# Three routers computed in column groups, and the first layer's scores in row groups, in a four-layer attention and feed-forward kernel

## What was changed

- The first attention layer's scores are four matmuls, one for each head, with 32 rows of the context and 32 rows of XNT in the same row group, each into a bank of its own (banks 0 to 3, one buffer). The masking of XNT goes. The causal mask is put in by a GpSimd select in place of an addition, the values are loaded by DMA straight to where they are used, the square for the RMS norm is on ScalarE, and the stages are spread over more turns.
- The block of the gates' chain and the block of the loop become one block; the loop is written out in full (head=B).
- The three routers have the weights as the stationary operand, padded to 32 columns, and 4 batches of XNT (512 columns) as the moving operand, in four column groups for 16 batches. The logits come out transposed, are copied to SBUF (one half by ScalarE, the other by VectorE) and turned back by TensorE, in two halves. This is how the gates of the input phase are computed already (`columns_of_batches`, `of_tokens`, `in_turn`).
- The PSUM banks are slices of one tensor.

```diff
@@ first attention layer
+        norm = NextNorm(nc, m, R, R.bank[7][:, 128:256], sums=R.token_sums)
+        ct, mb, mbm, dT, cT = m.sb("ct", 2, P), *(m.sb(n, 2, NH * P) for n in ("mb", "mbm", "dT", "cT"))
...
+        scores_at = R.psum[:, 0:NH, 0:P]
...
         with nc.Block() as block:
             @block.sync
             def _(sp):
+                def load(u, d, g):
+                    wait(sp, s_sc, NH * (u - 1))
+                    if u >= 2:
+                        load_context(u, d)
+                    wait(sp, s_mbm, u - 1)
...
+                    sp.dma_start(mb[:, d, :], src.partition_broadcast(P)).then_inc(s_mb[d], 16)
+                    if u >= 2:
+                        wait(sp, s_hp, u - 1)
+                        load_values(u, d)
+
+                sp.wait_ge(s_ones, 1)
+                for d in range(2):
+                    load_context(d, d)
+                    load_values(d, d)
                 sp.wait_ge(s_dve, 8)
                 sp.dma_start(scratch.ap().rearrange("b (h t) -> (b h) t", h=NH), maxT[:, :]).then_inc(s_scr, 16)
                 sp.wait_ge(s_scr, 16)
...
+                run_ticks(sp, B, 1, [(load, 0)], head=B)
...
+                def hide_future(u, d, g):
+                    pool.wait_ge(s_mb[d], pair_count(u, d))
+                    wait(pool, s_dT, u - 1)
+                    nc.gpsimd.affine_select(out=by_head(mbm[:, d, :]), in_=by_head(mb[:, d, :]), compare_op=ALU.is_ge,
+                                            fill=1e30, base=0, pattern=[[0, NH], [1, P]], channel_multiplier=-1) \
+                        .then_inc(s_mbm, 1)
...
+                run_ticks(pool, B, 1, [(hide_future, 0), (root, 3), (lambda u, d, g: norm.root(pool, u, d), 4),
+                                       (scale_heads, 2)], head=B)
...
+                def weigh(u, d, g):
+                    dve.wait_ge(s_sc, NH * (u + 1))
+                    dve.wait_ge(s_dT, u + 1)
+                    wait(dve, s_hp, u - 1)
+                    V.scalar_tensor_tensor(out=by_head(cT[:, d, :]), in0=scores_at, scalar=INV,
+                                           in1=by_head(dT[:, d, :]), op0=ALU.mult, op1=ALU.mult).then_inc(s_cT, 1)
...
-                    link(nc.vector.tensor_tensor(sq[:, d, :], hn[:, d, :], hn[:, d, :], ALU.mult))
...
+                run_ticks(dve, B, 1, [(weigh, 1), (mean_square, 3), (heads, 2), (residual, 4),
+                                      (lambda u, d, g: norm.normalise(dve, u, d), 5)], head=B)
...
                 def scores(u, d, g):
-                    inputs(pe, u, d)
-                    pe.wait_ge(s_qm, u + 1)
-                    wait(pe, s_cT, u - 1)
-                    nc.tensor.matmul(R.bank[d][:, 0:NH * P], ct[:, d, :], qm[:, d, :], start=True, stop=True) \
-                        .then_inc(s_sc, 1)
+                    pe.wait_ge(s_ct[d], pair_count(u, d))
+                    wait(pe, s_cT, u)
+                    for h in range(NH):
+                        r = slice(HD * h, HD * h + HD)
+                        nc.tensor.matmul(R.bank[h][:, 0:P], ct[r, d, :], R.XNT[r, u, :], start=True, stop=True) \
+                            .then_inc(s_sc, 1)
...
-                def mask_q(u, d, g):
-
-                    wait(act, s_sc, u - 1)
-                    for h in range(NH):
-                        ins = nc.scalar.activation(qm[:, d, h * P:(h + 1) * P], row(R.XNT, u), ACT.Identity,
-                                                   scale=R.head_of4[:, h, 0:1])
-                    ins.then_inc(s_qm, 1)
...
+                def square(u, d, g):
+                    act.wait_ge(s_hn, u + 1)
+                    wait(act, s_squares, u - 1)
+                    nc.scalar.activation(sq[:, d, :], hn[:, d, :], ACT.Square).then_inc(s_sq, 1)
...
@@ sorted feed-forward layer
-                for b in range(B):
-                    mm = T.matmul(R.bank[6][:, b * E:(b + 1) * E], R.XNT[:, b, :], wr[:, :], start=True, stop=True)
-                mm.then_inc(s_pe, 1)
-                turn_rows(4, B // 4)
+                for r in range(2):
+                    columns_of_batches(T, R, R.bank[2 + r], r, wr).then_inc(s_pe, 1)
+                turn_rows(4, 5)
+                for r in range(2):
+                    pe.wait_ge(s_copied[r], 1)
+                    for i in range(4):
+                        mm = T.transpose(R.bank[6 + r][:, i * P:(i + 1) * P], logitsT[:, r, i * P:(i + 1) * P],
+                                         R.ident[:, :])
+                    mm.then_inc(s_logits, 1)
+                turn_rows(5, B // 4)
...
@@ gated feed-forward layers
-                for b in range(B):
-                    mm = T.matmul(R.bank[7][:, b * E:(b + 1) * E], R.XNT[:, b, :], W["router"][:, :], start=True,
-                                  stop=True)
-                mm.then_inc(s_logits, 1)
+                for r in range(2):
+                    columns_of_batches(T, R, R.bank[4 + r], r, W["router"]).then_inc(s_logits, 1)
+                for r in range(2):
+                    pe.wait_ge(s_copied[r], 1)
+                    for i in range(4):
+                        mm = T.transpose(R.bank[6 + r][:, i * P:(i + 1) * P], logitsT[:, r, i * P:(i + 1) * P],
+                                         R.ident[:, :])
+                    mm.then_inc(s_turned, 1)
...
                 act.wait_ge(s_logits, 1)
-                nc.scalar.activation(score[:, :, :].rearrange("p b e -> p (b e)"), R.bank[7][:, :], ACT.Sigmoid) \
-                    .then_inc(s_score, 1)
+                nc.scalar.activation(logitsT[:, 0, :], R.bank[4][:, :], ACT.Identity).then_inc(s_copied[0], 1)
+                for r in range(2):
+                    act.wait_ge(s_turned, r + 1)
+                    nc.scalar.activation(in_turn(score[:, 16 * r:16 * r + 16, :]), of_tokens(R.bank[6 + r], E),
+                                         ACT.Sigmoid).then_inc(s_score, 1)
...
                 for n, (half, w) in enumerate(((gate_half, W["gate"]), (up_half, W["up"]))):
+                    if n == 1:
+                        dve.wait_ge(s_logits, 2)
+                        V.tensor_copy(logitsT[:, 1, :], R.bank[5][:, :]).then_inc(s_copied[1], 1)
                     dve.wait_ge(s_high, n + 1)
                     V.tensor_tensor(half[1][:, :], w[:, :], half[0][:, :].bitcast(F32), ALU.subtract) \
                         .then_inc(s_split, 1)
```

More of the change, by code:

```diff
@@ L108, in wait_alone, with columns_of_batches, of_tokens, in_turn @@
         dve.memset(R.carrier[:, :], 0.0)
+def columns_of_batches(T, R, bank, r, w, first=True, last=True, x=None):
+    x = R.XNT if x is None else x
+    for j in range(4):
+        b = 16 * r + 4 * j
+        mm = T.matmul(bank[32 * j:32 * j + 32, :], w[:, 0:32], x[:, b:b + 4, :].rearrange("p b t -> p (b t)"),
+                      start=first, stop=last)
+    return mm
+def of_tokens(bank, n):
+    return bank[:, :].rearrange("p (i j e) -> p j i e", i=4, j=4)[:, :, :, 0:n]
+def in_turn(ap):
+    return ap.rearrange("p (j i) e -> p j i e", j=4)
 def columns_of_batches(T, R, bank, r, w, first=True, last=True, x=None):
@@ L399, in phase_l0_xattn, with by_head, pair_count @@
         s_dve, s_act, s_pe, s_scr, s_gates = m.sem("dve"), m.sem("act"), m.sem("pe"), m.sem("scr"), m.sem("gates")
+        norm = NextNorm(nc, m, R, R.bank[7][:, 128:256], sums=R.token_sums)
+        ct, mb, mbm, dT, cT = m.sb("ct", 2, P), *(m.sb(n, 2, NH * P) for n in ("mb", "mbm", "dT", "cT"))
+        vaug = m.sb("vaug", 2, NH, HD + 1)
+        den, sq, hn, ss, vv, rr = (m.sb("den", 2, NH), m.sb("sq", 2, D), m.sb("hn", 2, D), m.sb("ss", 2, NH),
+                                   m.sb("vv", 2, NH), m.sb("rr", 2, NH))
+        scaled, s_scaled = m.sb("scaled", 2, D), m.sem("scaled")
+        s_ct, s_mb, s_cn = ([m.sem(f"{n}{d}") for d in range(2)] for n in ("ct", "mb", "cn"))
+        s_ones, s_mbm, s_dT, s_sc, s_cT, s_hp, s_hn, s_sq, s_squares, s_vv, s_rr, s_l0, s_l1, s_rms = (
+            m.sem(n) for n in ("ones", "mbm", "dT", "sc", "cT", "hp", "hn", "sq", "squares", "vv", "rr", "l0", "l1", "rms"))
+        scores_at = R.psum[:, 0:NH, 0:P]
+        INV = 1.0 / float(32) ** 0.5
+        def by_head(ap):
+            return ap.rearrange("p (h e) -> p h e", h=NH)
+        def pair_count(u, d):
+            return (u // 2 + 1) * 16 if isinstance(u, int) else u * 8 + (16 - 8 * d)
         with nc.Block() as block:
@@ new lines, in _, with root, scale_heads @@
+            @block.gpsimd
+            def _(pool):
+                nc.gpsimd.memset(vaug[:, :, :, :], 1.0).then_inc(s_ones, 1)
+                pool.wait_ge(s_rms, 1)
+                def hide_future(u, d, g):
[4 more added lines that the diff above has]
+                        .then_inc(s_mbm, 1)
+                def root(u, d, g):
+                    pool.wait_ge(s_vv, u + 1)
+                    wait(pool, s_l1, 2 * (u - 1))
+                    nc.gpsimd.tensor_tensor(rr[:, d, :], vv[:, d, :], R.minus_half[:, 0:NH], ALU.pow) \
```

(74 more changed lines are left out.)

154 lines of the change are left out of this document (39 added, 115 removed).

## The computation

```python
x = x + _L0_xattn_ref(_layernorm(x), ctx, ctx, igate_kernel, igate_bias, fgate_kernel, fgate_bias, rms_scale)
...
# first attention layer, one batch and one of its 4 heads of 32 (from the layer's setup)
log_f = log_sigmoid(fg)
cs = concatenate([0, cumsum(log_f)])
log_d = where(tri(s), (cs - cs.T)[1:, 1:] + ig.T, neg)
m = max(log_d, axis=-1)
d = exp(log_d - m)
c = q @ (k.T / sqrt(dh)) * d
n = maximum(sum(c, axis=-1), exp(-m))
h = c / (n + eps) @ v              # then an RMS norm per head

# second feed-forward layer: one of 8 experts for each token
logits = (x @ wg_red.T) @ wg_unit.T
gates = softmax(logits);  expert = argmax(gates);  score = max(gates)

# third and fourth feed-forward layers: 4 of 16 experts for each token
scores = sigmoid(x @ router.T)
... top 4 within the best 2 of 4 groups ...
out = sum over experts e of combine[:, e] * (silu(x @ gate[e].T) * (x @ up[e].T)) @ down[e].T
```

## Where the time went without the edit

| | |
|---|---|
| time, median of 3 | 1931.63 us |
| the profiled execution: its own time, its span | 1928.3 us, 1926.5 us |
| TensorE matmul busy | 1654.4 us (86%) |
| TensorE weight load busy (overlaps the matmuls) | 1314.2 us (68%) |
| VectorE busy | 1289.7 us (67%) |
| ScalarE busy | 1074.8 us (56%) |
| GpSimd busy | 918.4 us (48%) |
| granted TensorE clock, mean | 0.88 |

### Its profile

The page is one execution under the profiler, slowest core; times in us unless marked ns, Lnnn a source line. Parts: engine busy times, 40 slices in busy tenths (PEclk is TensorE's granted clock), DMA queues, the critical chain, the costliest instruction groups (busy, mean ns, idle before and its releaser), DMA issues. The chain is left out here.

```text
span 1926.5 us, 48441 instructions
## 1 busy us (share of the span) xinstructions
PE 1654.4 (86%) x14821; PEld 1314.2 (68%) x14821; DVE 1289.7 (67%) x3778; ACT 1074.8 (56%) x3607; POOL 918.4 (48%) x1041
## 2 busy tenths in 40 slices
PE   3888468999999998388399998899958899888999
PEld 1555347888888887388266666788835555567888
DVE  4788685666666662336478888666737898967555
ACT  2665116767676763155377876344428777743443
POOL 3788442333333331565356664233379888722220
PEclk8555559999999996699599999899969999989999
DMA  7332119995000001122000000000000000000000
GB/s 287 92 90 64 40 48 111 117 115 52 0 0 0 0 1 45 47 73 74 28 11 9 8 10 5 1 1 1 1 15 19 17 15 15 9 4 2 13 12 20
DMA packets 132437, 70.99 MB, mean 37 GB/s; under 512 B 46192, under 2 KB 122880, under 8 KB 131936
## 3 DMA queue, kind: packets, MB, share of 16 engines
q1 hardware_dynamic: 129824, 64.36, 17.8%
q0 software_dynamic: 2496, 5.13, 0.8%
HBM read 43.28 MB, written 26.18 MB: 36 GB/s over the span
## 5 line engine op out<-in xcount | busy, mean ns | idle before, releaser
L1320 ACT ACTIVATE a_prob<-bank,a_neg_max 128x128 f32<-128x128 f32 x1024 | 281.8, 422 | 35.7 <-DVE a_neg_max L1099 35.3
L944 ACT ACTIVATE a_prob<-bank,a_neg_max 128x128 f32<-128x128 f32 x512 | 180.8, 379 | 125.9 <-DVE a_neg_max L865 125.9
L1099 DVE TENSOR_REDUCE a_neg_max<-bank 128x4 f32<-128x512 f32 x256 | 164.0, 682 | 75.9 <-PE bank L1224 75.9
L1234 PE MATMUL bank<-ident,a_prob 128*128 128x128 f32 x1024 | 164.8, 285 | 34.5 <-DVE a_probT L1106 26.1
L921 POOL TENSOR_TENSOR a_prob<-a_prob,a_rden 128x512 f32<-128x512 f32 x128 | 130.6, 1040 | 123.7 <-DVE a_rden L903 123.7
L1068 POOL TENSOR_TENSOR a_qk_rstd<-a_qk_var,minus_half 128x32 f32<-128x32 f32 x32 | 173.7, 5429 | 27.3 <-DVE a_normed L1137 26.2
L1234 PEld LDWEIGHTS bank<-ident,a_prob 128*128 128x128 f32 x1024 | 114.6, 144 | 72.5 <-ACT a_prob L1320 35.6
L192 POOL TENSOR_TENSOR a_ln_rstd<-a_ln_var,minus_half 128x1 f32<-128x1 f32 x96 | 53.3, 555 | 219.0 <-DVE a_ln_var L187 219.0
L865 DVE TENSOR_REDUCE a_neg_max<-bank 128x4 f32<-128x512 f32 x128 | 82.5, 686 | 102.4 <-PE bank L780 99.0
L2032 DVE TENSOR_TENSOR mlp_wact<-mlp_act,mlp_choice 128x512 f32<-128x512 f32 x128 | 88.5, 692 | 92.4 <-PE bank L1841 91.9
L1875 ACT ACTIVATE mlp_sil<-bank 128x512 f32<-128x512 f32 x128 | 76.6, 598 | 119.1 <-DVE mlp_act L2025 85.6
(11 more groups left out here) (385 smaller groups left out, 4537.3 us busy)
## 6 DMA issues: line engine op xcount, KB each, us to landing
expert_rows<-a_zeros SPq DMA_DIRECT2D x16, 1088.0 KB, 17.2
m_mb<-running_max_rows SPq DMA_DIRECT2D x32, 256.0 KB, 3.3
f_w<-in_experts SPq DMA_DIRECT2D x64, 64.0 KB, 1.8
a_cv<-in_ctxT SPq DMA_DIRECT2D x64, 64.0 KB, 1.8
mlp_x_slot<-expert_rows SPq DMA_DIRECT2D x46, 64.5 KB, 1.8
mlp_w<-in_f_w1b SPq DMA_DIRECT2D x8, 258.0 KB, 4.4
X<-in_x SPq DMA_DIRECT2D x4, 512.0 KB, 5.2
ctxT<-in_ctxT SPq DMA_DIRECT2D x1, 2048.0 KB, 10.9
```

Of the source, the lines that this page charges most:

```text
L944: ins = nc.scalar.activation(prob[:, h, odd, i * P:(i + 1) * P], R.bank[2 + odd][:, i * P:(i + 1) * P], ACT.Exp, bias=neg_max[:, odd, i:i ...
L1099: V.tensor_reduce(neg_max[:, q, :], sc, AX.X, ALU.max, negate=True).then_inc(s["maxed"], 1)
L1234: mm = T.transpose(R.bank[TURN_BANK][:, i * P:(i + 1) * P], prob[:, d, q, i * P:(i + 1) * P], R.ident[:, :])
L1320: ins = nc.scalar.activation(prob[:, d, q, i * P:(i + 1) * P], R.bank[2 + q][:, i * P:(i + 1) * P], ACT.Exp, bias=neg_max[:, q, i:i + 1])
```

## Expected

The prediction took a nearly full TensorE, with GpSimd close behind, to bound the first layer's loop, and the routers to be serial stretches. Savings of 25 + 2 + 17 + 7 = 51 us gave 1881 us, range 1852 to 1907.

## On the chip

Faster: a run takes 2.7% less time than it did.

The kernel after takes 1880.99 us (median of four, 1878.9 to 1881.39) beside 1932.8 us before (median of four as well, 1931.14 to 1934.34): a ratio of 0.973, 95% interval 0.9713 to 0.9747, 51.8 us less. The profiled execution after has a span of 1879.6 us, that of before 1926.5 us, so the two traces differ by 46.9 us; the execution of before that was profiled was some 4 us shorter than the median.

The account below looks back on a forecast made before the run.

Parts of the forecast that it names:

- The routers lie on the path: Three routers: serial stretches in which other engines wait, 13.8 us before the first gated layer's experts, about 13.5 us sorted.
- The gated layers' experts start when the second split of the weights ends: Two gated layers: router shrinks to two rounds of 1.07 us; experts start near 5.2 us, not 13.8; 17 us together.
- The sorted layer's router gives 7 us: Sorted layer: two rounds, two copies, eight transposes and halved reductions take about 6.5 us of 13.5, saving 7 us.
- TensorE sets the loop's unit: First layer's loop: TensorE nearly full; scores fall from 2.07 to about 0.8 us, a unit from 4.32 to 3.5, saving 25 us.
- The loads that wait for values two units back: First layer's loop after the change: these loads, with TensorE and VectorE needing about 3.1 us, bound a unit near 3.4 us.
- The merged blocks give 2 us: Merged blocks of the first attention layer: 2 us more, supported by no row of the profile.
- The loads' chain could become serial: Unrolled loop: landing to values serial at about 6 us a unit, 53 us more, near 1960 us; slower given 0.04.

## Looking back

### Why the prediction was right, and where it was not

The forecast was 1881 us in a range of 1852 to 1907, and 1880.99 us was measured. The time fell because three serial routers became short (28.6 us of the 51.8 us, with the routers alone changed: 1900.38 us) and because a unit of the first attention layer's loop went from 4.32 to 3.47 us (the other 23 us, by subtraction). Both sizes were near the forecast, 24 and 27 us; the reason given for the second was wrong. The forecast had TensorE's scores set the unit; it was set by VectorE and GpSimd in each other's way: a shorter mask on GpSimd alone took 0.36 us off a unit, row groups for the scores alone 0.05 us.

- *The routers lie on the path, since the engines wait for them.* Right. With them alone in column groups the kernel took 0.9865 of its time (0.984 to 0.9891).
- *The gated layers' experts start when the second split of the weights ends, some 5.2 us after the router's start in place of 13.8 us, 8.5 us each.* The mechanism was right: TensorE was released by that split, 5.5 us after the router's start. The router itself was mis-sized (3.33 us in place of twice 1.07 us), but the split behind it took 1.22 us in place of 1.48 us, and its end came near the forecast. The term was still too small, because it left out the clock. The long router ran at the lower of TensorE's two clocks, a granted 0.50, and the first 2.6 us of expert products after it too; after the short router they ran at a granted 1.00, a matmul every 0.23 us in place of 0.42 us. The two gated routers gave 9.5 and 9.2 us.
- *The sorted layer's router gives 7 us.* It gave 9.8 us in the pair of traces. Its softmax started 16.3 us after the weights were ready in the kernel before and 6.5 us in the kernel after: the eight column-group matmuls took 2.52 us, and the copies and transposes ran beside each other. From the router's first matmul to the softmax it was 14.7 us before and 4.8 us after, where the forecast had 13.5 and 6.5 us.
- *TensorE sets the loop's unit, so fewer columns of scores shorten it.* This is the step that failed. TensorE was busy for 89% of the loop before, and its scores did fall from 2.07 to 0.81 us, but with the row groups alone put into the kernel before a unit took 4.27 us and the whole 1928.89 us, no change (0.9982 to 1.0011): TensorE's busy time fell from 83.6 to 66.3 us of 94 us and it waited for VectorE instead. A busy share near full was taken for a bound. The view of waits of the kernel before had a sign of it (60 to 183 us; total us, times, longest): in these 123 us VectorE waited for 3.6 us in all, TensorE for 11.3 us on ScalarE's masks alone, and GpSimd for 18 us on VectorE's variances.

```profile
PE bank L564 <- ACT m_qm L594: 11.3, 24, 0.5
POOL m_ln_rstd L192 <- DVE m_ln_var L187: 9.6, 28, 0.4
POOL m_rr L510 <- DVE m_vv L540: 8.4, 29, 0.3
...
DVE m_cT L521 <- issue: 3.4, 12, 0.3
...
DVE m_den L529 <- PE bank L572: 0.2, 1, 0.2
```

- *What held the loop before: VectorE and GpSimd in each other's way.* GpSimd's addition of the causal mask, 1.26 us a unit, made VectorE's square of 0.3 us last 0.70 us, and GpSimd in turn waited for VectorE's variances. With only that addition replaced by the select (and GpSimd's loop written out for it) a unit took 3.96 us and the whole 0.9954 of the time (0.9938 to 0.9971); the square fell to 0.31 us. With only the square left out of the kernel before, the unit fell by 0.15 us for an operation of 0.68 us, because the next operation that met the addition stood still in its place. Which of the two engines held up the other more isn't separated by these runs. The Trainium skill (SBUF — State Buffer, Who interferes with whom) says that a VectorE instruction with two SBUF inputs contends with a GpSimd instruction that reads SBUF, and calls the port pair that they share an exclusive lock. The trace agrees: a square that starts 0.21 us after GpSimd's addition takes 1.20 us and ends 0.15 us after it.
- *Behind these two came TensorE.* With GpSimd's select put into the kernel before TensorE is busy for 97%, and in the kernel after with the scores over all rows a unit takes 3.76 us, 0.29 us more, with TensorE at 97% again. So the row groups do give 0.29 us a unit, once the rest of the change is in place. The Trainium skill (TensorE: Matmul & The Clock Gate, Part 3: Packing small matmuls) has matmuls of 32 rows in distinct row groups run concurrently; the trace agrees, eight records in 0.81 us in place of 1.91 to 2.05 us over all rows.
- *The loads that wait for values two units back bound a unit near 3.4 us.* Wrong, though the number was near. With those loads issued a turn later a unit took 3.46 us in place of 3.47 us. VectorE bounds the loop after the change: it waited for 3.4 us of 94 us, and for nothing with the loads a turn later, where an operation on four columns that stands still beside GpSimd's select grew from 0.30 to 0.61 us instead. The square put back on it costs 0.19 us a unit (1886.28 us), and the loop kept on VectorE, ScalarE and SyncE's queue, with register waits and VectorE's small memsets, 0.26 us (1884.22 us).
- *The merged blocks give 2 us, by no row.* The loop's first weighting came 2.4 us earlier, though not by the merging alone: the stretch from the running maxima to that weighting took 10.3 us before, 9.6 us with GpSimd's select alone in the kernel before, 8.9 us after, and 7.9 to 9.1 us in all five kernels with one block. The blocks were never merged alone, so what that gives stays open.
- *The loads' chain could become serial, 6 us a unit and 1960 us in all.* It didn't: a unit took 3.47 us.

So the 0.85 us of a unit are no single part's: taken back one by one from the kernel after, the row groups cost 0.29, the loop's form 0.26 and the square 0.19 us, and put alone into the kernel before the select gives 0.36 us and the row groups 0.05 us. These prices depend on what else is in place, and don't add up to a sum. ScalarE's masking went out together with the row groups, for 0.05 us. GpSimd's copy of the values and the spreading of the stages over more turns weren't tried alone, so their shares stay open.

That the sum came out within a microsecond is luck, since errors met: the routers gave 28.6 us and not 24 us, and the attention part 23 us and not 27 us, some 3 us of which went in the phase behind it.

### What to carry to other kernels

In a software pipeline over several engines the bound needn't be the engine with the highest busy share; here it was one that waits for hardly anyone. Look for the engine that hardly appears as a waiter in the view of waits, and at the mean duration of its operations for those that are longer than their form explains. In this loop some of VectorE's operations ended only when GpSimd's beside them did, so an operation on GpSimd made shorter by 0.6 us was worth more (0.36 us a unit) than one of 0.68 us on VectorE taken away (0.15 us). Small-output matmuls with the many columns on the stationary side (32 matmuls of 8 or 16 columns, 13.7 us) were worth turning around into column groups here, where other engines waited for them.

### What the runs showed of the hardware that was not expected

- Through the whole long router, and in the first 2.6 us of expert products behind it, the granted clock was 0.50 (the lower of the two levels, 1.2 GHz); in the first 4.4 us of products behind the short router it was 1.00 (2.4 GHz).
- An operation of VectorE on 128 x 4 elements with one input took 0.47 us on average in place of 0.17 us in the kernel without the square, where it met GpSimd's addition: one of them lasted 0.65 us and ended 0.02 us after the addition, so a small operation stood still as well as a large one. A reduction over 128 columns beside the same addition took its usual 0.29 us.
- The first feed-forward layer, the same code everywhere, lasts longer behind the loop written out in full: from the start of its projection to the start of its last expert matmul, 94.1 to 94.6 us in the four kernels with the loop written out on all engines, 90.7 to 92.1 us in the six where VectorE, ScalarE and SyncE's queue keep it. The extra time shows as TensorE waiting for the experts' weights (29.1 in place of 21.9 us in the two main traces). Its cause wasn't tried.
- Among the sorted layer's tiles the time from the softmax to the last turned tile varied from 139.5 to 149.0 us in the ten traces whatever the kernel (before 143.5, after 148.0, the kernel before without the square 149.0, with the select alone 139.5). TensorE's waits for the loads of tiles varied with it, from 33.0 to 48.4 us, though not in step in every trace. So the 4.5 us that the kernel after seems to lose there aren't put down to the change, and medians of single kernels a few us apart prove little; the loops were compared in the traces.
